# A mixture-of-experts phase with three chunks of its shared expert ahead of the routed experts, in place of two

### What is the reference?

```python
def _L3_ffn_ref(x, router_w, router_b, w_gate, w_up, w_down, sw_gate, sw_up, sw_down):
    D, F, E, K, CAP_FACTOR = 256, 352, 16, 2, 1.25
    def _mlp(h, wg, wu, wd):
        return jax.nn.silu(h @ wg) * (h @ wu) @ wd
    N = b * s                                     # 2048 tokens
    C = int(np.ceil(CAP_FACTOR * N * K / E))      # 320 slots of an expert
    probs = jax.nn.softmax(x_tokens @ router_w + router_b, axis=-1)
    vals, idx = jax.lax.top_k(probs, K)
    vals = vals / (jnp.sum(vals, axis=-1, keepdims=True) + 1e-09)
    ...
    within = (pos < C).astype(x.dtype)            # what is over capacity is dropped
    expert_inputs = jnp.zeros((E, C, d), x.dtype).at[idx_flat, pos_c].add(x_pair)
    expert_outputs = jax.vmap(_mlp)(expert_inputs, w_gate, w_up, w_down)
    gathered = expert_outputs[idx_flat, pos_c] * (vals_flat * within)[:, None]
    output_tokens = gathered.reshape(N, K, d).sum(axis=1)
    return x + _mlp(x, sw_gate, sw_up, sw_down) + output_tokens.reshape(b, s, d)
x = x + jnp.tanh(g_ffn[3]) * _L3_ffn_ref(_layernorm(x, axis=-1), ...)
```

### Which lines change?

The shared expert's chunk 2 moves from behind the routed experts to ahead of them. Its gate and up products and their multiplication by VectorE become the last steps of the attention phase; its down product stands on TensorE between the token transposes of expert 0 and expert 0's gate and up products, and VectorE adds it to x before it multiplies expert 0's gate and up products. Chunk 3 stays behind. VectorE now combines chunks 0 and 1 ahead of adding chunk 3's down product, and then combines chunks 2 and 3. The load of expert 2's weights, which go into the slot of the shared expert's first copy, now waits for chunk 2's down product in place of chunk 1's. Nothing is computed more or less than before.

```diff
@@ -560,7 +560,9 @@
         y3_halves = y3_back.rearrange("n (h d) -> (n h) d", h=2)
 
-        SHARED = ((0, 1), (2, 3))
+
+        SHARED = ((0, 1, 2), (3,))
+        BEFORE = 3 * len(SHARED[0])
 
         LA = {0: 0, 2: 1, 3: 2}
@@ -666,7 +668,9 @@
                 ("next product", 0, 2), ("next product", 1, 0), ("next pos", 2), ("next up", 1, 1), ("next yT", 3),
                 ("next product", 1, 1), ("next res", 1), ("next lg", 3), ("next top", 3), ("next up", 1, 2),
                 ("next product", 1, 2), ("next pos", 3), ("next res", 3), ("next down", 0), ("next res", 2),
-                ("next scatter", 2), ("next down", 1), ("next scatter", 3)]}
+                ("next scatter", 2), ("next down", 1), ("next scatter", 3), ("next up", 2, 0),
+                ("next up", 2, 1), ("next product", 2, 0), ("next up", 2, 2), ("next product", 2, 1),
+                ("next product", 2, 2)]}
 
         def steps16(L):
 
@@ -687,8 +691,7 @@
 
         def shared_order(half):
 
-            a, b = SHARED[half]
-            return [("up", a), ("up", b), ("down", a), ("down", b)]
+            return [("up", c) for c in SHARED[half]] + [("down", c) for c in SHARED[half]]
 
         def tile_steps():
 
@@ -1292,6 +1295,7 @@
                         last.then_inc(RP.filled, 1)
 
                 tokens_of(0)
+                shared_down(p, v, 0, SHARED[0][2])
                 for e in range(E3):
                     s = (e + 1) % 3
                     pe.wait_ge(ew_loaded[s], 16 * EWN * ((e + 1) // 3 + 1))
@@ -1609,7 +1613,7 @@
                 tokens_of(0)
                 for e in range(E3):
                     for m in range(3):
-                        silu(v, 3 * 2 + 3 * e + m, CAP)
+                        silu(v, BEFORE + 3 * e + m, CAP)
                     if e + 1 < E3:
                         tokens_of(e + 1)
                     if e >= 3:
@@ -1621,7 +1625,7 @@
                     act.activation(v["ye"][:, e % 3, 1, :], bk[:, D:2 * D], ACT.Identity, scale=v["w"][:, e, 1:2]).then_inc(RP.read, 1)
                     bk = RP.get(act, p, "dn", e, 1)
                     act.activation(v["ye"][:, e % 3, 2, 0:DH], bk[:, 0:DH], ACT.Identity, scale=v["w"][:, e, 2:3]).then_inc(RP.read, 1)
-                for n in range(3 * 2 + 3 * E3, len(items)):
+                for n in range(BEFORE + 3 * E3, len(items)):
                     silu(v, n, CH)
 
             for p in range(NPH):
@@ -2634,19 +2638,22 @@
                     dve.wait_ge(xe_loaded[e % 3], 16 * 3 * (e // 3 + 1))
                     destinations(v["first"][:, e], v["w"][:, e], v["df"][:, e], v["dest"][:, e], v["xe"][:, e % 3, :, D:YW],
                                  spare3[:, e], float(e), False)
+                    if e == 0:
+                        expert_out(p, E3, SHARED[0][2], lambda t: gate)
                     for m in range(3):
-                        product(v, 6 + 3 * e + m, e, 0, m, e % 2, CAP)
+                        product(v, BEFORE + 3 * e + m, e, 0, m, e % 2, CAP)
                 for what, c in shared_order(1):
                     if what == "down":
-                        combine(p, v, SHARED[0][c % 2])
+                        for d in SHARED[0][0:2]:
+                            combine(p, v, d)
                         expert_out(p, E3, c, lambda t: gate)
                         continue
 
                     dve.wait_ge(RP.filled, RP.n(p, "dn", E3 - 2 + c % 2, 1))
                     for m in range(3):
-                        product(v, 6 + 3 * E3 + 3 * SHARED[1].index(c) + m, E3, c, m, c % 2, CH)
+                        product(v, BEFORE + 3 * E3 + 3 * SHARED[1].index(c) + m, E3, c, m, c % 2, CH)
                 dve.wait_ge(RQ.read, RQ.emptied)
-                for c in SHARED[1]:
+                for c in (SHARED[0][2], SHARED[1][0]):
                     combine(p, v, c)
 
             for p in range(NPH):
@@ -2766,7 +2773,7 @@
                         sp.wait_ge(RQ.filled, RQ.n(6, "out", NC - 1, 1))
                     if i == 3:
 
-                        sp.wait_ge(RQ.filled, RQ.n(p, "dn", E3, SHARED[0][1], 1))
+                        sp.wait_ge(RQ.filled, RQ.n(p, "dn", E3, SHARED[0][2], 1))
                     elif i > 3:
                         sp.wait_ge(RP.filled, RP.n(p, "dn", e - 3, 1))
                     g, u, d = (A[pre + n][e] if 0 <= e < E3 else A[pre + "s" + n] for n in ("w_gate", "w_up", "w_down"))
```

### What did one profiled run look like?

One profiled execution on the slowest core, in us unless ns is written; L12 is line 12 of the kernel. 1 busy time (PEld: TensorE's weight loads), 2 busy tenths in 40 slices (PEclk: granted clock), 3 DMA queues, 4 the chain that ended last, 5 costly groups with the idle time before them and its releaser, 6 DMA issues.

```text
span 1355.8 us, 19939 instructions
## 1 busy us (share of the span) xinstructions
PE 1210.1 (89%) x7169; PEld 765.8 (56%) x7171; DVE 688.5 (51%) x1989; ACT 471.1 (35%) x903; POOL 290.6 (21%) x370
## 2 busy tenths in 40 slices
PE   4999979999999866799998799994799897999997
PEld 2555444345667725545545599993345554666664
DVE  5665453577545685765645522224555782222214
ACT  1154524443232182135442133331565421222220
POOL 4200020020200103121023422222421362222220
PEclk9699989999999987799899599996899997999999
DMA  9993010001000100010002766655000134454425
GB/s 255 283 303 100 1 59 1 0 1 63 1 1 1 35 1 0 2 21 1 1 33 78 246 210 214 213 186 173 1 1 1 34 130 141 157 157 157 150 63 185
DMA packets 107775, 124.09 MB, mean 92 GB/s; under 512 B 16834, under 2 KB 92223, under 8 KB 107679
## 3 DMA queue, kind: packets, MB, share of 16 engines
q1 hardware_dynamic: 100686, 103.93, 26.0%
q0 software_dynamic: 6992, 18.88, 3.7%
HBM read 73.93 MB, written 48.86 MB: 91 GB/s over the span
## 4 chain that ended last, share of the span: by engine, by line
PE 81%; DVE 6%; issue 6%; ACT 3%; POOL 2%; DMA 1%; SPq 1%; another core or an unknown queue 0%; DVEq 0%; POOLq 0%; ACTq 0%
PE bank L1234 10%; PE bank L849 6%; PE bank L775 5%; PE bank L1268 5%; PE bank L1277 5%; PE bank L869 5%; PE bank L910 4%; PE bank L1060 3%; PE bank L1308 3%; PE bank L913 3%; PE bank L758 2%; PE bank L716 2%; PE bank L1017 2%; PE bank L952 2%; PE bank L1069 2%
## 5 line engine op out<-in xcount | busy, mean ns | idle before, releaser
L1234 PE MATMUL bank<-scratch 128*128 128x320 f32 (+3 forms) x480 | 152.2, 474 | 0.6 <-issue 0.6
L2110 DVE TENSOR_REDUCE scratch<-bank 128x2 f32<-128x308 f32 x256 | 104.1, 471 | 55.7 <-PE bank L849 55.3
L1387 ACT ACTIVATE scratch<-bank 128x512 f32<-128x512 f32 x192 | 99.1, 603 | 63.4 <-PE bank L876 49.1
L1234 PEld LDWEIGHTS bank<-scratch 128*128 128x128 f32 (+1 forms) x480 | 86.6, 184 | 57.3 <-issue 26.1
L1755 POOL TENSOR_SCALAR rstd<-mv 128x4 f32<-128x4 f32 x36 | 9.1, 254 | 478.6 <-DVE mv L1891 463.3
L2624 DVE TENSOR_TENSOR scratch<-scratch,bank 128x320 f32<-128x320 f32 (+3 forms) x60 | 31.4, 525 | 157.3 <-PE bank L1234 143.8
L849 PE MATMUL bank<-scratch 32*128 32x308 f32 x512 | 81.8, 518 | 3.8 <-DVE scratch L2110 1.7
L2607 DVE TENSOR_TENSOR scratch<-bank,weights 128x512 f32<-128x512 f32 x39 | 27.0, 692 | 103.2 <-PE bank L1268 98.2
L1268 PEld LDWEIGHTS bank<-scratch 128*128 128x128 f32 x624 | 77.7, 196 | 2.6 <-issue 0.6
L1268 PE MATMUL bank<-scratch 128*128 128x128 f32 x624 | 78.1, 280 | 0.3 <-issue 0.3
L775 PE MATMUL bank<-weights,scratch 128*128 128x256 f32 x320 | 74.1, 388 | 4.5 <-DVE scratch L2063 3.1
(11 more groups left out here) (392 smaller groups left out, 2242.1 us busy)
## 6 DMA issues: line engine op xcount, KB each, us to landing
scratch<-in_L_ffn_W SPq DMA_DIRECT2D x47, 512.0 KB
x_slots<-zeros SPq DMA_DIRECT2D x1, 17680.0 KB, 72.9
scratch<-y_back SPq DMA_DIRECT2D x16, 512.0 KB, 8.1
scratch<-in_L_ffn_w_gate SPq DMA_DIRECT2D x16, 352.0 KB
scratch<-in_L_ffn_w_up SPq DMA_DIRECT2D x16, 352.0 KB
x_slots<-zeros SPq DMA_DIRECT2D x1, 5200.0 KB, 89.0
scratch<-x_slots SPq DMA_DIRECT2D x39, 130.0 KB, 2.9
y_back<-zeros SPq DMA_DIRECT2D x1, 4352.0 KB, 37.3
```

What stands on the lines that cost most here:

```text
L1234: last = pe.matmul(bk[0:fn, 0:n], w[s][:, k, m * P:m * P + fn], moving(k), start=k == 0, stop=k == DK - 1)
L1387: act.activation(v["PT"][:, n % 2, j, :], bk[:], ACT.Exp, scale=float(v["hd"]) ** -0.5).then_inc(RP.read, 1)
L2110: dve.tensor_reduce(v["mx"][:, TPC * c + t, r, 2 * m:2 * m + 2], bk[:, 0:2 * M].rearrange("p (e k) -> p e k", k=M), AX.X, ALU.max)\
```

### What were the times without the change?

| What | Before |
|---|---|
| time, median of 3 runs | 1345.11 us (1345.02 to 1346.54) |
| the profiled execution's own time | 1357.88 us |
| its span | 1355.8 us |
| PE busy | 1210.1 us, 89% |
| DVE busy | 688.5 us, 51% |
| ACT busy | 471.1 us, 35% |
| POOL busy | 290.6 us, 21% |
| mean granted TensorE clock | 0.933 |
| share of PE in the chain that ended last | 81% |

### What was expected?

TensorE was taken to bound the last phase; moving 10.4 + 5.3 = 15.7 us ahead, with experts 3.3 us later, ends TensorE 12.4 us earlier. VectorE's queue leaves 9 to 10 us off 1345.11: 1335.5 us, range 1332.5 to 1340.

### Faster or slower?

New time over old: 0.9927, so faster.

The kernel after takes 1336.43 us (1336.32 to 1337.3), the kernel before 1345.18 us (1345.02 to 1346.54), four runs of each: 8.75 us less, a ratio of 0.9927 with a 95% interval of 0.9911 to 0.9943. (These ratios are not the quotients of the two medians, which is 0.9935 here.) In a second timing the same pair took 1336.3 and 1348.46 us, a ratio of 0.9914 (0.9898 to 0.9931).

A forecast was written before the change was run, and what follows sets the result against it.

The forecast's parts named there:

- TensorE's work sets the last phase, and only idle time can be won: Last phase: TensorE bounds it from the first routed expert on; 10.4 us of gate and up fit the 8.70 us idle stretch.
- The slow clock as a separate term: Ahead of and in expert 0: clock 0.50 goes; transposes about 1.2 us instead of 1.90, 24 matmuls 6.7 instead of 9.12.
- How far the experts move back: Expert 0's gate and up end at 1145.4 instead of 1142.1, so the experts run 3.3 us later.
- TensorE's end: End of TensorE's work: 1346.3 + 3.3 - 15.7 = 1333.9, which is 12.4 us earlier.
- a term that was taken too large: Behind the experts: half the shared expert's two chunks, 10.4 + 5.3 = 15.7 us, leaves the end.
- The end of VectorE: Last combine on VectorE: expected to end near 1342, against 1352.4, less a microsecond or so for shared DMA engines.
- That microsecond: End of kernel: a microsecond or so lost where the first stores share the DMA engines with the results' loads.
- The queue on VectorE: Behind TensorE's end: two combines, 2.6 us each, and the last chunk's residual add queue before the last two combines.
- The time: Whole kernel: 9 to 10 us off 1345.11, so 1335.5 us; chance of faster by over 0.2% 0.94.
- The way in which it could have failed: Chunk 2's products pass VectorE only once tokens arrive: experts 15.7 us later, 1346 us, no gain; chance within 0.2% 0.04.

### Why was the prediction right?

The main cause of the gain is that chunk 2's gate and up products, 10.46 us of TensorE work that used to stand behind the routed experts, now fill the 8.70 us in which TensorE waited for the scattered tokens, and that the slow clock behind that wait is gone as well. From the shared expert's first down product to the last combine the kernel takes 230.3 us instead of 241.3. With one wait added that brings the idle time back and leaves every other part of the change in place, that stretch took 242.1 us, and the kernel 1346.34 us against 1348.08 of the kernel before: all of the gain was gone.

**TensorE's work sets the last phase, and only idle time can be won.** The prediction said that. It held up to chunk 3's gate and up products. From the end of chunk 1's down product to the end of expert 0's gate and up products TensorE needed 20.3 us before and 23.1 us after, although the latter holds 15.9 us of additional work. So 13.1 us of waste went: 8.70 us idle, 2.5 us in expert 0's matmuls at the slow clock (9.12 against 6.62 us), 0.75 us in the transposes (1.90 against 1.15 us), 0.57 us in an issue gap, and some 0.5 us by which the rows of neighbouring matmul groups overlap. Behind chunk 3's gate and up products VectorE sets the end of the kernel after, as is said below.

**The slow clock as a separate term.** The prediction took expert 0's matmuls at the full clock after the change. It held: the granted clock was 0.50 there before and 1.00 after. That this is caused by the idle time, and worth time by itself, was shown with filler: eleven matmuls that nothing reads, 9.6 us of them, put into the idle stretch of the kernel before, kept the clock at 1.00, brought expert 0's matmuls to 6.70 us and made the whole stretch 2.6 us shorter (238.7 us), while nine of them, which left 1.35 us idle, let the clock fall for some 3.4 us and won 1.2 us (240.1 us). The Trainium skill, "TensorE: Matmul & The Clock Gate", in "The HAM clock gate", says that this clock has just two levels, 1.2 and 2.4 GHz. The traces agree: the granted clock is 0.50 or 1.00 and lies between only where a stretch holds a change of level, and expert 0's matmuls of the kernel with nine fillers take 873 ns at most and 432 ns at best. Its section "Why this matters for your kernels" advises against long idle gaps between bursts of matmuls. The filler runs agree that such a gap costs clock, and show that here a gap of 1.35 us, with a second one of 0.57 us behind it, was already long enough.

**How far the experts move back.** Predicted was 3.3 us later. Measured was 2.8 us: expert 0's gate and up end 33.8 us into the stretch instead of 30.9.

**TensorE's end.** Predicted was 12.4 us earlier, measured 11.6. The experts were 0.5 us earlier than forecast, but the work behind expert 0 became only 14.4 us shorter and not 15.7. Most of that difference is a wait of 0.84 us, which was missed: chunk 3's down product stands directly behind its own gate and up products, and has to wait for VectorE's last multiplication, which the other chunk's work used to cover. With chunk 2's down product put back behind the experts that wait was gone. The rest, 0.5 us, is a term that was taken too large: the products of two chunks needed 31.25 us together and those of chunk 3 alone 10.57 + 5.46 us, which is 15.2 us less.

**The end of VectorE.** Predicted was a last combine some 10.4 us earlier, less a microsecond for stores that share the DMA engines with the results' loads. Measured was 11.0 us. That microsecond was mis-sized: the combines waited only 0.29 us for loads. The queue on VectorE was forecast rightly as what sets the end, but too long: the last combine was to end 8.1 us behind TensorE, and ended 6.6 us behind it (6.1 before). From its last multiplication for chunk 3 on, VectorE did two combines, four additions of the down product and two combines with 0.45 us of idle time in all. So TensorE's end came 0.8 us later than forecast and the work behind it was 1.5 us shorter; that these two misses nearly cancel is luck.

**The time.** Predicted was 1335.5 us in a range of 1332.5 to 1340; measured 1336.43 and, in a second timing, 1336.3 us. The gain was forecast as 9 to 10 us. It was 8.75 us in one timing and 12.2 in another, because the kernel before took 1345.18 us in one and 1348.46 in the other, while the kernel after took the same. The stretch that the change touches says 11.0 us, which taken off 1345.11 would be 1334.1 us. So the gain was larger than forecast, and that the time came within 1 us of the forecast is in part luck. Why the kernel before differs by 3 us from one timing to the other was not settled; on one chip its 19 runs lay between 1341.54 and 1349.72 us.

**The way in which it could have failed.** The prediction named a time of 1346 us, for the case that chunk 2's products get nothing done before the tokens are there. With TensorE made to wait for them it was 1346.34 us. In the kernel after this doesn't happen: VectorE's three multiplications for chunk 2 keep up with TensorE. The last one ends at 1123.35 in its trace, while TensorE is still at expert 0's transposes, and the down product starts at 1123.48 without a wait.

**What was worth nothing.** The 5.3 us of chunk 2's down product were moved along, but fill no idle time. With this product put back behind the experts the stretch took 229.2 us instead of 230.3, and the kernel 1334.88 us against 1336.3 on the same chip. The loads of the experts' results then started 3.5 us earlier and this won little, as TensorE's end stayed within half a microsecond of where it was. The other half of the 1.1 us is the last combine, which followed TensorE's end by 6.1 us again and not by 6.6.

### What carries over to other kernels?

When independent work can stand at either end of a phase, its place matters only as far as it fills a wait: look for the stretch in which the limiting engine is idle, put there what covers it, and count the slow clock behind the wait as part of it. Work beyond the length of the wait only moves the end. Where runs scatter as much as the change is worth, measure it between two events that both traces have, and ahead of which the kernels are the same.

### What did the runs show of the hardware that was not expected?

TensorE's granted clock fell after an idle time of only 1.35 us, with a second one of 0.57 us behind it. In the kernel with nine fillers TensorE was busy 9.90 of the 10 us up to 1115, stood still from 1114.90 to 1116.25, did its transposes in 1.21 us and was idle once more for 0.57 us; the clock was still 1.00 up to 1117, 0.85 on average in the next microsecond and 0.50 in the three after that. With eleven fillers, where only the second of these idle times was left, it stayed at 1.00. Each is one trace, so how often the clock falls after such a pause is not shown.

```profile
1105.00:1115.00 10.00, 9.90 (x29) 4.97 (x27) 1.37 (x4) 0.00 (x0) 4.80 (x5) 1.00 0.34 110
```

```profile
1118.00:1121.00 3.00, 2.96 (x6) 2.01 (x7) 0.00 (x0) 0.39 (x1) 0.00 (x0) 0.50 0.82 240
```

So covering most of a wait may leave a good part of the clock's cost: nine fillers covered 7.9 of the 8.7 us and won 1.2 us, eleven overshot and won 2.6 us.
